# Clips of the ternary weights moved to GpSimd, eleven absolute sums to VectorE, gates and biases loaded earlier

## The diff under test

It does five things. The sixteen clips go from VectorE to GpSimd, in program order between the rotary sums, the power of the feed-forward norm (which stands ahead of the last four clips) and the gating of b2. Of the sixteen absolute sums ScalarE keeps five (halves 0, 2, 4, 6, 14) and VectorE takes eleven; the last four roundings (halves 12 to 15) go from ScalarE to VectorE. The gates are loaded as one row of four numbers early in the queue and spread over the partitions by a matmul with ones. The queue's order changes: feed-forward chunks 1, 2, 3, 7 come later, the biases b1 and b2 come ahead of the second layer's first query weights. In step 3 TensorE's weight products, outputs and total are put in another order. The diff is cut to these parts; "..." marks what is left out, mostly new names of semaphores and one buffer.

```diff
-ABS_ON_ACT = 12
+ROUNDED_ON_ACT, ABS_ON_ACT = 12, (0, 2, 4, 6, 14)
...
-        SC, QHB, QHB2, QBB, QRB, QDB, PVB, TOTB, OUTB = (0, 1), 2, 7, 3, 3, 5, 2, (3, 2), 7
+        SC, QHB, QHB2, QBB, QRB, QDB, PVB, TOTB, OUTB = (0, 1), 2, 7, 3, 3, 5, 2, (4, 3), 7
...
             load_qrkr(0)
+            for n, g in (("g_xattn", 0), ("g_ffn", 2)):
+                sp.dma_start(gates_row[:, g:g + 2], w[n]).then_inc(gates_in, 16)
             load_wq(1)
             load_kcq(1)
             load_kckv(0)
             load_qrkr(1)
-            load_ffn(0, 0, 3)
+            load_ffn(0, 0, 1)
             load_wq(2)
-            load_ffn(0, 3, 4)
-            for n, g in (("g_xattn", 0), ("g_ffn", 2)):
-                sp.dma_start(gates[:, g:g + 2], w[n].to_broadcast([P, 2])).then_inc(gates_in, 16)
+            load_ffn(0, 1, 3)
             load_kcq(2)
             load_wo(0)
+            load_ffn(0, 3, 4)
             load_qrkr(2)
             load_kckv(1)
             load_ffn(0, 4, 5)
@@ -348,25 +351,26 @@
             load_ffn(0, 5, 6)
             load_wo(1)
             load_qrkr(3)
-            load_ffn(0, 6, 8)
+            load_ffn(0, 6, 7)
             load_kckv(2)
             load_wo(2)
             load_kcq(4)
             load_qrkr(4)
+            load_ffn(0, 7, 8)
             load_kckv(3)
             load_kcq(5)
             load_qrkr(5)
             load_wo(3)
-            load_wq(4)
             load_kcq(6)
-            sp.wait_ge(rope_mul, QK * GROUPS)
-            sp.dma_start(b2[0:S], w["b2"].to_broadcast([S, D])).then_inc(b2_in, 16)
             load_qrkr(6)
             sp.wait_ge(terned, 2 * 2)
             for i in range(2):
                 sp.dma_start(b1[i][0:S], w["b1"][:, i * F // 2:(i + 1) * F // 2]
                              .to_broadcast([S, F // 2])).then_inc(b1_in, 16)
+            sp.wait_ge(rope_mul, QK * GROUPS)
+            sp.dma_start(b2[0:S], w["b2"].to_broadcast([S, D])).then_inc(b2_in, 16)
             load_kcq(7)
+            load_wq(4)
             load_qrkr(7)
...
                 loaded(pe, kcq_in, G)
                 loaded(pe, qrkr_in, G)
+                if G == GROUPS + 1:
+                    pe.wait_ge(inv_made, 2)
...
-                if G == GROUPS - 1:
-                    pe.wait_ge(inv_made, 2)
...
                 pe.wait_ge(summed, g + 1)
-                if g == 0:
-                    pe.wait_ge(rope_mul, QK * 2 + 1)
+                pe.wait_ge(*((lat_out, 2), (wt_out, 1))[g])
...
+                if last_of_0:
+                    wt(GROUPS)
                 scores(G, 3)
-                if last_of_0:
-                    total(1)
                 if queries and ly == 0:
                     for j in range(1 if before else 0, QK):
                         qb(n, j)
@@ -634,29 +637,28 @@
                 if before and queries:
                     out_(G - 1, (0,))
                 if last_of_0:
-                    wt(GROUPS)
+                    out_(G - 1, (2,))
+                    v_(GROUPS)
                 if G in (GROUPS, 2 * GROUPS - 1):
                     keep_warm(WARM_SOFTMAX[G == GROUPS], lat_bank(G))
                 turn(G)
-                if G == 1:
-                    total(0)
+                if last_of_0:
+                    total(1)
                 if before and queries:
                     out_(G - 1, (1,))
-                if last_of_0:
-                    v_(GROUPS)
                 pv(G)
                 if last_of_0:
                     wt(GROUPS + 1)
                 if queries and ly == 0:
                     qr_(n)
-                if last_of_0:
-                    out_(G - 1, (2,))
                 if ly == 0:
                     lat_(G)
                 if last_of_0:
                     out_(G - 1, (3,))
                 if queries:
                     qd_(n)
+                if G == 1:
+                    total(0)
...
+            pe.wait_ge(gates_in, 32)
+            nc.tensor.matmul(ps[:, QHB, 0:4], ones[0:1, :], gates_row[:, :], start=True,
+                             stop=True).then_inc(gates_spread, 1)
             qr_(0)
             pe.wait_ge(kv_roped, 1)
...
             qd_(0)
+            pe.wait_ge(gates_done, 1)
             qh(1, (0, 1))
...
-                if i >= 2:
-                    act.wait_ge(absed, i - 1)
-                nc.scalar.activation(abs_out[:, i % 2, :], raw(n)[:, half], ACT.Abs,
+                k = ABS_ON_ACT.index(i)
+                if k >= 2:
+                    act.wait_ge(absed, k - 1)
+                nc.scalar.activation(abs_out[:, k % 2, :], raw(n)[:, half], ACT.Abs,
                                      accum_out=asum[:, i:i + 1]).then_inc(absed, 1)
...
-                if i % (2 * UP) == 0:
-                    act.wait_ge(inv_made, g + 1)
+                act.wait_ge(inv_made, g + 1)
                 nc.scalar.activation(whole(n)[:, half], raw(n)[:, half], ACT.Copy,
                                      scale=winv[:, g:g + 1]).then_inc(rounded, 1)
...
-                more(2)
                 if last_of_0:
                     take_wt(GROUPS)
+                more(2)
                 if queries and ly == 1:
                     take_qh(n)
                 for c in range(LC):
                     take_turned(G, c)
-                more(3)
                 if last_of_0:
                     take_v(GROUPS)
+                more(3)
                 act.wait_ge(pv_done, G + 1)
                 nc.scalar.activation(flat(ctxT[:, :, :]), ps[:, PVB, 0:N], ACT.Copy,
                                      scale=1.0 / P_SCALE).then_inc(pv_out, 1)
+                if last_of_0:
+                    more(5)
...
+            act.wait_ge(gates_spread, 1)
+            nc.scalar.activation(gates[:, :], ps[:, QHB, 0:4], ACT.Tanh).then_inc(gates_done, 1)
...
-            step(0, [[], []] + spread(absolute, 0, 0, 2, 3))
-            step(1, spread(absolute, 5, 1, 1, 1, 0) + [[(round_, 0), (absolute, 8), (absolute, 9)]])
-            act.wait_ge(gates_in, 32)
-            nc.scalar.activation(gates[:, :], gates[:, :], ACT.Tanh).then_inc(gates_done, 1)
-            step(2, [[(kv_high, False), (round_, 1)], [(round_, 2)], [], [(absolute, 10), (absolute, 11)],
-                     [(round_, 3), (round_, 4), (round_, 5)]])
-            step(3, spread(round_, 6, 1, 1, 0, 2, 2))
-            round_(12)
+            step(0, [[], [], [], [(absolute, 0)], [(absolute, 2)]])
+            step(1, [[(absolute, 4)], [], [], [(absolute, 6)], [(round_, 0)]])
+            step(2, [[(kv_high, False), (round_, 1)], [(round_, 2)], [], [(round_, 3)],
+                     [(round_, 4), (round_, 5), (round_, 6)]])
+            step(3, [[], [], [(absolute, 14)], [(round_, 7)], [(round_, 9), (round_, 10), (round_, 11)],
+                     [(round_, 8)]])
 
             act.preload_act_table(ACT.Gelu)
             take_v(GROUPS + 1)
-            round_(13)
             take_wt(GROUPS + 2)
-            round_(14)
...
             take_wt(GROUPS + 3)
-            round_(15)
...
             def sum_abs(g):
-                dve.wait_ge(absed, (2 * UP, ABS_ON_ACT)[g])
-                if g == 1:
-                    dve.wait_ge(absed_dve, 2 * CHUNKS - ABS_ON_ACT)
+                on_act = sum(i < 2 * UP * (g + 1) for i in ABS_ON_ACT)
+                dve.wait_ge(absed, on_act)
+                dve.wait_ge(absed_dve, 2 * UP * (g + 1) - on_act)
...
-            def ternary(i):
-
-                n, half, _ = weights_of(i)
-                dve.wait_ge(rounded, i + 1)
-                nc.vector.tensor_scalar(tern(n)[:, half], whole(n)[:, half], 1.0, -1.0, ALU.min,
-                                        ALU.max).then_inc(terned, 1)
+            def round_(i):
+
+                n, half, g = weights_of(i)
+                nc.vector.tensor_scalar(whole(n)[:, half], raw(n)[:, half], winv[:, g:g + 1], None,
+                                        ALU.mult).then_inc(dve_rounded, 1)
...
-            step(0, [[], [], [], [], [(qd_low, 1)], []])
-            step(1, [[], [], [(sum_abs, 0)], [(inverse, 0)], [(qd_low, 2)], []])
-            step(2, [[(ternary, 0)], [(kv_low, False)], [(ternary, 1)], [(ternary, 2)],
-                     [(absolute, 12), (absolute, 13), (qd_low, 3), (ternary, 3), (absolute, 14),
-                      (ternary, 4)], []])
-            step(3, [[(absolute, 15)], [(sum_abs, 1)], [(inverse, 1)], [(ternary, 5)],
-                     [(ternary, 6), (ternary, 7), (ternary, 8), (ternary, 9), (add_first, 0),
-                      (ternary, 10)], []])
+            step(0, [[], [], [], [], [(absolute, 1), (qd_low, 1)], []])
+            step(1, [[(absolute, 3)], [(absolute, 5)], [], [],
+                     [(absolute, 7), (sum_abs, 0), (qd_low, 2), (inverse, 0), (absolute, 8)], []])
+            step(2, [[(absolute, 9)], [(kv_low, False)], [], [],
+                     [(absolute, 10), (absolute, 11), (qd_low, 3), (absolute, 12), (absolute, 13)], []])
```

(37 more changed lines are left out.)

## What the kernel has to compute

```python
x = x + tanh(g_xattn[0]) * L0_xattn(layernorm(x), ctx, ...)
x = x + tanh(g_ffn[0])   * L0_ffn(layernorm(x), w1, b1, w2, b2)
x = x + tanh(g_xattn[1]) * L1_xattn(layernorm(x), ctx, ...)
x = x + tanh(g_ffn[1])   * L1_ffn(layernorm(x), W0, bias0, W1, bias1)

def xattn(hidden_q, kv_c, Wq, w_kc_q, w_kc_kv, W_qr, W_kr, Wo):
    q_hk = (hidden_q @ Wq.T).reshape(b, s, H, K)
    q_big = einsum('bshk,hkq->bshq', q_hk, w_kc_q)      # layer 0: then rope
    kv_r = rope(kv_c)
    q_r = einsum('bshq,hqr->bhsr', q_big, W_qr)
    k_r = einsum('bld,hdr->bhlr', kv_r, W_kr)
    attn = softmax(einsum('bhsr,bhlr->bhsl', q_r, k_r))
    ctx_lat = einsum('bhsd,hkd->bhsk', einsum('bhsl,bld->bhsd', attn, kv_r), w_kc_kv)
    return merge_heads(ctx_lat) @ Wo.T

def weight_quant(w):                                     # of L0_ffn
    scale = clip(mean(abs(w)), 1e-8)
    return clip(round(w / scale), -1, 1) * scale

def bitlinear(x, w, b):
    xq = activation_quant(layer_norm(x))
    return xq @ weight_quant(w).T + b

def L0_ffn(x, w1, b1, w2, b2):
    return bitlinear(gelu(bitlinear(x, w1, b1)), w2, b2)
```

## The kernel as it stood

| | us |
|---|---|
| time, median of 3 runs (lowest to highest) | 219.71 (219.32 to 219.97) |
| profiled execution, its own time | 218.88 |
| span of its slowest core, which the trace shows (all cores: 212.3 to 217.1) | 217.1 |
| TensorE busy, matmuls | 194.9 (90%) |
| VectorE busy | 124.2 (57%) |
| ScalarE busy | 120.2 (55%) |
| GpSimd busy | 15.7 (7%) |
| HBM read, mean over the span | 227 GB/s |

### One profiled run, no edit

How to read it: one execution, slowest core, us unless ns; L and a number is a source line. 1 busy time by engine, 2 the same in 40 slices (tenths; PEclk the granted TensorE clock), 3 DMA queues, 4 the chain that set the end, 5 groups by cost and what they waited for, 6 DMA issues and landing times.

```text
span 217.1 us, 3777 instructions; the slowest of 8 cores (212.3 to 217.1 us)
## 1 busy us (share of the span) xinstructions
PE 194.9 (90%) x1518; PEld 156.7 (72%) x1518; DVE 124.2 (57%) x282; ACT 120.2 (55%) x239; POOL 15.7 (7%) x23
## 2 busy tenths in 40 slices
PE   8498999749999998599879788999999999998994
PEld 7397897738678773376647668986878876767983
DVE  1109383326324967845786855077987886926603
ACT  2010357963379558665946671258777597563810
POOL 1005004000400040001120100000000000000000
PEclk9759999996999999889979999999999999999999
DMA  4999999499999999939999979998602405010001
GB/s 96 247 339 320 326 347 317 153 336 336 318 352 342 325 343 352 363 95 246 282 340 279 328 257 326 319 326 349 242 0 62 183 0 196 8 34 0 3 3 42
DMA packets 10416, 49.54 MB, mean 228 GB/s; under 512 B 1552, under 2 KB 2160, under 8 KB 6432
## 3 DMA queue, kind: packets, MB, share of 16 engines
q1 hardware_dynamic: 10400, 49.31, 69.5%
HBM read 49.08 MB, written 0.23 MB: 227 GB/s over the span
## 4 chain that ended last, share of the span: by engine, by line
PE 35%; issue 31%; DMA 16%; DVE 9%; SPq 3%; ACT 3%; POOL 1%; POOLq 0%; DVEq 0%
DMA kcq<-in_kcq 13%; PE ps L590 5%; PE ps L429 4%; DMA wq<-in_wq 4%; PE ps L444 3%; PE ps L780 3%; PE ps L768 3%; PE ps L725 2%; PE ps L559 2%; PE ps L544 2%; PE ps L487 2%; SPq L340 2%; PE ps L473 2%; PE ps L576 1%; DVE stat L1252 1%
## 5 line engine op out<-in xcount | busy, mean ns | idle before, releaser
L429 PE MATMUL ps<-xnT,wq 128*128 128x112 f32 x256 | 34.6, 290 | 3.7 <-DMA wq<-in_wq 3.3
L429 PEld LDWEIGHTS ps<-xnT,wq 128*128 128x128 f32 x256 | 33.2, 205 | 5.0 <-DMA wq<-in_wq 3.9
L590 PE MATMUL ps<-wo,lat 128*112 128x384 f32 (+2 forms) x104 | 31.4, 434 | 0.2 <-ACT lat L803 0.2
L796 ACT ACTIVATE prob<-ps,mxn 112x375 f32<-112x375 f32 x32 | 18.2, 570 | 17.4 <-DVE mxn L1058 17.3
L1058 DVE TENSOR_REDUCE mxn<-ps 112x1 f32<-112x375 f32 x32 | 17.2, 546 | 17.0 <-PE ps L535 16.6
L535 PE MATMUL ps<-kvT,qd 128*112 128x375 f16 x96 | 20.8, 328 | 1.8 <-ACT prob L796 1.6
L590 PEld LDWEIGHTS ps<-wo,lat 128*112 128x112 f32 x104 | 15.9, 178 | 8.6 <-issue 2.4
L675 PE MATMUL ps<-ones 128*128 128x128 f32 x144 | 19.8, 297 | 1.0 <-POOL half_neg L1323 1.0
L1031 DVE SCALAR_TENSOR_TENSOR ffn<-ffn 128x512 f16<-128x512 f32 x32 | 20.2, 685 | 0.4
L675 PEld LDWEIGHTS ps<-ones 128*128 128x128 f32 x144 | 18.8, 211 | 1.3 <-POOL half_neg L1323 1.0
L1072 DVE TENSOR_TENSOR roped<-ps,ropeq 128x448 f32<-128x448 f32 (+1 forms) x30 | 13.7, 523 | 9.0 <-PE ps L457 8.8
(11 more groups left out here) (135 smaller groups left out, 277.0 us busy)
## 6 DMA issues: line engine op xcount, KB each, us to landing
ffn<-in_ffn SPq DMA_DIRECT2D x16, 1024.0 KB, 16.4
wo<-in_wo SPq DMA_DIRECT2D x8, 1024.0 KB, 13.0
wq<-in_wq SPq DMA_DIRECT2D x7, 1024.0 KB, 10.5
kcq<-in_kcq SPq DMA_DIRECT2D x8, 768.0 KB, 15.0
qrkr<-in_qrkr SPq DMA_DIRECT2D x4, 640.0 KB, 22.1
kckv<-in_kckv SPq DMA_DIRECT2D x8, 256.0 KB, 13.7
qrkr<-in_qrkr SPq DMA_DIRECT2D x4, 512.0 KB, 8.0
wq<-in_wq SPq DMA_DIRECT2D x4, 256.0 KB, 8.1
```

The lines of the kernel that those rows point to most:

```text
L429: last = nc.tensor.matmul(ps[:, qh_bank(G, h), h * S:(h + 1) * S], wq[:, G % 2, h, c], xnT[:, c], start=(c == 0), stop=(c == DK - 1))
L590: last = nc.tensor.matmul(ps[0:S, bank, cols], lat[:, G % 2, h], wo[:, G % 2, h, cols], start=(first and h == 0), stop=(final and h == HG ...
L796: nc.scalar.activation(prob[0:S, h, :], ps[0:S, SC[h % 2], 0:L], ACT.Exp, bias=mxn[0:S, h:h + 1], accum_out=rsum[0:S, h:h + 1]).then_inc(e ...
```

## Measured

New time over old: 0.9676, so faster.

The changed kernel takes 212.14 us (median of 4 runs, 211.2 to 214.0); the kernel before took 219.51 us (median of 4 runs on the same chip, 218.91 to 219.97). The ratio is 0.9676 with an interval of 0.9605 to 0.9747: 3.2% faster.

What follows compares the result with a forecast made beforehand. In the first layer's four attention groups TensorE was taken to set the pace and the transfers its waits. The sum was 219.7 - 4.2 (transfers) - 2.3 (fourth group) = 213.2 us, GpSimd neutral, range 210.8 to 216.8.

Steps and rivals of the forecast that it cites:

- Transfers: First layer, third group: loading the gates as one row and reordering the queue removes both query- and key-weight waits, 4.2 us.
- The stretch from 38 to 43 us at 153 GB/s: Dip in the transfer rate before the change, put down to two small gate broadcasts; it cost about 2.9 us.
- The fourth group: First layer's fourth group: moving rounding and absolute sum out of the softmax, independent matmuls in gaps, total behind transposes: 2.3 us.
- GpSimd: Clips on GpSimd take about 1.4 us each, so the norm's power is not late; eleven sums replace clips on VectorE: neutral.
- The slower outcome: Integer clips beside busy VectorE take 4 us, GpSimd is 8 us late with the norm's power: 222 us; slower, chance 0.07.

## Afterwards

### Why the prediction came out right, and where its terms were wrong

The main cause of the 7.4 us is the fourth group of the first layer, where TensorE no longer stands idle in the softmax. Take the way from the third group's transposes of its softmax weights to the transposes of the quantised activations, with which the first feed-forward net begins: as medians over the eight cores it fell from 37.18 to 32.69 us, 4.5 of the 6.05 us by which the median span fell. A kernel with only the new share of sums and roundings, with queue, TensorE's order and the engine of the clips as before except that the total (two small matmuls that sum the weights' absolute values over the partitions) stands behind the fourth group's transposes, got there in 33.58 us and had a ratio of 0.9744 (0.9621 to 0.9866) to the kernel before.

The total, 213.2 us forecast and 212.14 measured, is right, but two of its terms were off in opposite directions, the first by 1.9 to 2.5 us too much and the second by 2.2 us too little. That the sum came so close is luck.

**Transfers, forecast at 4.2 us: too large.** That the waits for the third group's query and key weights would go was right: on the eight cores a single one of 0.31 us is left. Their size was read from the slowest core and taken for the kernel's. There the key weights were 3.09 us late; on the seven other cores that wait was 0 to 1.03 us, and both waits together 0.47 to 3.27. The stretch from 38 to 43 us at 153 GB/s, put down to the gates' broadcast, was that core's too: the seven other cores, with the same broadcasts, moved 276 to 330 GB/s in that slice of the profile. What made the dip is not shown. Over eight cores 1.75 us were gained up to the transposes of the second group (between the slowest cores of the two traces 5.23, but there 2.93 us went the other way in the feed-forward net). Putting the whole queue back made that part 3.91 us longer than in the changed kernel, gave 1.48 us back in the feed-forward net, and cost about 2.3 us in the whole kernel's time.

**The fourth group, forecast at 2.3 us: too small.** That the roundings between the exponentials and the absolute sum between the normalisations held TensorE up was right, and so was the wait of 1.62 us for the total, which all eight cores showed. What was missing is the clock, and a wait of 0.71 us ahead of the third scores: they needed the first exponential, whose maximum came behind a clip on VectorE. These lines are from the kernel before: that clip, the maxima, the first exponential, a rounding, the third scores, the second exponential behind the rounding; then the last normalisation, the weight products and the transposes.

```profile
84.65 0.68 DVE L1117 TENSOR_SCALAR ffn<-ffn 128x1024 bf16<-128x1024 int32 x1
85.25 1.00 DVE L1058 TENSOR_REDUCE mxn<-ps 112x1 f32<-112x375 f32 x2
85.82 0.57 ACT L796 ACTIVATE prob<-ps,mxn 112x375 f32<-112x375 f32 x1 [0.87 <-DVE mxn L1058]
86.39 1.14 ACT L859 ACTIVATE ffn<-ffn,stat 128x1024 int32<-128x1024 f32 x1
86.54 0.69 PE L535 MATMUL ps<-kvT,qd 128*112 128x375 f16 x3 [0.71 <-ACT prob L796]
87.43 0.56 ACT L796 ACTIVATE prob<-ps,mxn 112x375 f32<-112x375 f32 x1
...
90.62 0.41 DVE L1065 TENSOR_SCALAR prob<-prob,rinv 112x375 f32<-112x375 f32 x1
90.85 2.83 PE L487 MATMUL ps<-kcq,qrkr 128*64 128x128 f32 x24
93.60 1.74 PE L544 MATMUL ps<-ident,prob 112*125 112x112 f32 x12
```

These are windows of TensorE in the fourth group (stretch, length, busy time and count of each engine, granted clock, share and rate of the transfers), first of the kernel before and then of the changed one:

```profile
85.80:90.40 4.60, 1.41 (x7) 0.62 (x6) 4.20 (x11) 4.51 (x10) 0.00 (x0) 1.00 0.99 369
90.90:93.60 2.70, 2.70 (x25) 2.37 (x24) 0.44 (x4) 0.00 (x0) 0.00 (x0) 0.50 0.46 188
```

```profile
82.70:84.00 1.30, 1.30 (x24) 1.20 (x24) 1.04 (x3) 0.66 (x2) 0.00 (x0) 1.00 0.97 321
```

Before, TensorE was busy for only 1.41 of 4.60 us in the softmax; the 24 weight products behind it ran at a granted clock of 0.50 (1.2 GHz) and took 2.83 us (1.93 to 2.83 over the cores). After, the same products run at 1.00 and take 1.53 us on every core. On the slowest core of each trace the idle time between the scores and the transposes fell from 0.71 + 0.90 + 1.62 = 3.23 to 0.75 us, and the clock gave back 1.3 us more. Together that is 3.8 of the 4.1 us by which the way to the quantised activations is shorter on these two cores (36.66 against 32.59 us); the rest is not split further.

**TensorE's new order and the new share of work do not add.** The forecast put them into one term. In the kernel before, the new order alone brought 3.05 us of this stretch; the new share, with the total moved, brought 3.60; both together bring 4.49. In the changed kernel, putting the order back, except for the total, changed the stretch by 0.13 us (32.82 against 32.69). What either of them owes to the total alone is open, since all these runs have it behind the transposes. On the slowest core of the kernel before the fourth scores ended at 88.82 us, the weight products took at most 2.83 us, and the last normalisation ended at 91.03; so without the wait for the total the transposes could have started at 91.03 to 91.65 us and not at 93.60. By this estimate from the rows the move of the total alone is worth 2 to 2.6 us. It was not measured.

**GpSimd, forecast as neutral: not contradicted.** The estimate was 1.4 us for a clip; it took 1.04 us alone and 1.36 at most. Clip 11 was done 1.03 us before the norm's variance was there. With the clips on VectorE again the kernel had the same ratio, 0.9672 (0.959 to 0.9755), though a median span 2.1 us longer on another chip, so that a gain of up to 2 us by GpSimd is not excluded. The slower outcome, a clip of 4 us, did not come near.

**Not foreseen: a new wait behind the gain.** With everything about 6 us earlier and the DMA engines busier (a share of 1.01 to 1.02 between 83 and 105 us over the cores, where it was 0.81 to 0.97), the last group's rotary and key weights came up to 3.98 us late in the feed-forward net, and as TensorE works in order, the second product's transposes waited behind them. On the slowest core of the changed kernel the stretch from the transposes of the quantised activations to those of the second product's input took 18.14 us, on the two best 13.14. The wait is not all of it: a core without it took 14.83 us, as its first sixteen feed-forward products took 5.35 us at a mean granted clock of 0.68, and 3.66 us at 1.00 on one of the best. Queuing that load ahead of 1 MB for the second layer removed the wait on all cores; its worth in whole time was not resolved (ratio 0.9631, 0.9426 to 0.9836, against 0.9676).

### What to carry to other kernels

Idle time of TensorE in a short chain of small operations costs a second time where the products behind it then run at half the clock; take foreign work of the other engines out of the chain, or fill the idle time with independent products, but do not add what each of the two brings alone: here they brought 3.60 and 3.05 us, and 4.49 together. Read a wait on all cores before it goes into a sum: the slowest core of one execution can have waits that its neighbours lack, as the 3.09 us here against 0 to 1.03. When a first part gets faster, look at which later load was just in time.

### What the runs showed of the hardware that was not expected

VectorE and GpSimd slowed each other down. In the changed kernel VectorE's roundings of 128 by 1024 took 0.74 and 0.75 us, and between them twice 1.52 us, where clips ran beside them; two clips took 1.36 and 1.33 us there, and half of all clips 1.04 us or less. With the clips on VectorE all four roundings took 0.75 us. The Trainium skill, in the page "SBUF — State Buffer", section "SBUF: two separate sides", says that the port pair these two engines share is locked for a whole instruction by a GpSimd operation or by a VectorE operation in a 2-port perf mode, whichever starts first, and that "the other fully blocks". The trace agrees in that a rounding beside a clip took its own 0.75 us and 0.77 us more, and that the clips beside roundings grew by 0.3 us; the waits themselves and VectorE's mode are not in the trace.

TensorE's clock also fell behind the wait of 3.09 us for the key weights on the slowest core of the kernel before: in the 4.9 us that followed the granted clock was 0.65 in the mean of its two levels, and sixteen products took 3.54 us that take 1.93 at 1.00. The wait cost about half its own length again (1.6 us).

```profile
48.30:53.20 4.90, 4.90 (x28) 4.84 (x29) 2.56 (x8) 1.70 (x4) 0.00 (x0) 0.65 1.01 342
49.69 3.54 PE L444 MATMUL ps<-qhk,kcq 128*128 128x112 f32 x16
```
